# Layer-0 queries of a two-layer transformer block: the head gates folded into the query weights, q rounded straight from PSUM, its rest on VectorE

## The chip, the cores and the metric

The kernel runs on one core of a Trainium2 chip, as one program and one launch. The metric is the device time in microseconds. The engines are TensorE (matrix products, written PE in the profile), VectorE (DVE), ScalarE (ACT), GpSimd (POOL) and SyncE (SP), which issues the DMAs here.

## The reference

Input x is 8 sequences of 512 tokens with 128 channels, float32. Each of two layers normalizes x, and adds an attention and a feed-forward part to it. The part that matters here is the attention of layer 0, with 16 heads of 8 channels:

```python
Q = (x @ wq.T + bq).reshape(b, l, h, hd).transpose(0, 2, 1, 3)
K = (x @ wk.T + bk).reshape(b, l, h, hd).transpose(0, 2, 1, 3)
scores = jnp.einsum('bhqd,bhkd->bhqk', Q, K) / scale        # scale = sqrt(8)
scores = jnp.where(causal[None, None], -1e9, scores)
head_gates = jnp.einsum('bp,bph->bh', policy_w, gates)       # from x's mean over the tokens
scores = scores * head_gates[:, :, None, None]
attn = jax.nn.softmax(scores, axis=-1)
```

A gate is one number for each sequence and head. It multiplies the scores, so it may as well multiply q, or the columns of wq that make that head's q. Layer 0's other part is a channel mix (`W_r`, `W_k`, `W_v` on x and x shifted by one token). Layer 1 has another attention and a feed-forward part with FP4 quantized weights; the change doesn't touch it.

## The kernel before

**Stages.** A front computes, one sequence ("turn") after the other, q, k, v and the channel mix of layer 0 (`layer0_front`). The attention of layer 0 (`attention`) follows on the same queues, then the front and the attention of layer 1. The engines' programs are written out by hand; each engine runs its own list in order, and semaphores (`wait_ge`, `then_inc`) tie them.

**Split of q and k.** The score products run in bf16. q and k are therefore split into three bf16 parts each: the value rounded, the rest rounded, and the rest of that. `qp` and `kp` hold the three parts, in two buffers used by turns. SP stores them to HBM (`store_k`, `store_q`: three DMAs each, L212 and L205) and loads them again as "quads" of heads (`load_quad`, four DMAs, L220).

**q's path.** TensorE multiplies w0's first matrix with xt (the normalized x, transposed) into the PSUM bank ps_q (`queries`, L386). VectorE's `scale_q` (L638) multiplies by the gate of the sequence (qscale, a column, since channels are partitions here) and adds the scaled bias into qf. ScalarE rounds qf to bf16 (`round_q`, L493), GpSimd subtracts (L792, qrest), ScalarE rounds the rest (`round_q_rest`, L497), GpSimd subtracts again (L801). k's path is another: ScalarE rounds from PSUM with the bias (`round_k`, L483), VectorE takes the rest from PSUM (`rest_k`, L628), ScalarE rounds it (L487), VectorE subtracts (`split_k`, L632).

**Order in one turn n of the front.**
- TensorE: keys(n), values(n), channel(n) (L392, needs xk and xr), receptance(n), the transposes of the next x, later_sums(n) (L405 to L409), queries(n−1), feed(n).
- ScalarE: round_q(n−2), round_k(n), copy_values(n), relu, sigmoid, square, copy_xt(n+1) (L473), round_q_rest(n−2), round_k_rest(n), normalize_tiles(n+2) (four instructions), copy_later(n). A round_q also waits until the store of the q two sequences back has landed, as it overwrites that buffer.
- VectorE: gate_mix(n−1) (L645), rest_k(n), in turns 1 to 3 a piece of the FP4 weight quantization (`quantize_weights`, L1300 is its last), mixes(n+1), split_k(n), scale_q(n−1). `mixes` is three instructions of 128x512: the difference of neighbouring tokens (L609), xk (L611) and xr (L612).
- GpSimd: two sums of values (L786, L788), the rest of q(n−2) (L792), x + mix (L797), the last part of q(n−2) (L801).
- SP: store_k(n), then store_q(n−2). Ahead of turn 7's stores it issues the loads of the first three quads.

**Hand-over to the attention.** The attention splits its work into units: five to a quad. For each unit fill_a (L899, L911) writes scores into a ring of three PSUM slots and VectorE reduces them to maxima (`reduce_a`, L1029); then the maxima are split, transposed and placed by DMA (`place_max`, L1247), and fill_b (L928) computes the scores again, less the maxima, for the exponentials (L1117). Twelve units of fill_a run ahead of the first fill_b. Three of them, on both TensorE and VectorE, are already called in the front's last turn (`next(lead)`). After them VectorE has `scale_q(7)`, then the reductions of units 3 to 11, a memset of the PSUM bank that held q (L1090), and unit 12 onwards. SP's queue then holds store_k(7), store_q(5), store_q(6), store_q(7), one more quad of loads, and `place_max`.

Of the kernel before, what the change touches and what calls it, by code (L numbers as in the profile page):

```python
# [10 lines left out]
ALU = mybir.AluOpType  # L11
ACT = mybir.ActivationFunctionType
AX = mybir.AxisListType

P = 128
NB = 8
T = 512
TT = T // P
D = 128
# [223 lines left out]
def layer0_front(nc, sem, a, x, ones, ident, tri, identb, amask, kh, rowb, colb, w0, w1, nlater, gpos, wy, wsc,  # L243
# [5 lines left out]
    with ExitStack() as c:  # L249
# [3 lines left out]
        def bank(name):  # L253
# [17 lines left out]
        qf = sb("qf", [P, T])  # L271
# [11 lines left out]
                 "v_summed bv_ready bv_mm v_ones").split()  # L283
# [32 lines left out]
        def tensor(pe, lead):  # L316
# [64 lines left out]
            def queries(m):  # L381
                if m == 0:
                    pe.wait_ge(s["gates_done"], 1)
                else:
                    pe.wait_ge(s["q_ready"], m)
                nc.tensor.matmul(ps_q[:, :], w0[:, 0, :], xt[:, m % 3, 1:T + 1], start=True, stop=True).then_inc(s["q_mm"], 1)  # L386
# [66 lines left out]
        def scalar(act):  # L453
# [35 lines left out]
            def round_q(m):  # L489
                act.wait_ge(s["q_ready"], m + 1)  # L490
                if m > 1:
                    act.wait_ge(q_stored[stored_by(m - 2)], stored_count(m - 2) + STORED)
                nc.scalar.activation(qp[:, m % 2, 0, :], qf[:, :], ACT.Identity).then_inc(s["q_round"], 1)  # L493
# [72 lines left out]
        def vector(dve, lead):  # L566
# [67 lines left out]
            def scale_q(m):  # L634
                dve.wait_ge(s["q_mm"], m + 1)
                if m > 0:
                    dve.wait_ge(s["q_split"], m)
                nc.vector.tensor_scalar(qf[:, :], ps_q[:, :], qscale[:, m:m + 1], qbias[:, m:m + 1], ALU.mult, ALU.add).then_inc(s["q_ready"], 1)  # L638
# [41 lines left out]
            def gate_scales():  # L680
                dve.wait_ge(s["spread"], 1)
                line.step(nc.vector.tensor_scalar(qscale[:, :], gate_q, RMS8, None, ALU.mult))
                for side in range(2):
                    line.step(nc.vector.tensor_scalar(gpos[:, :, :].rearrange("p b (g r a) -> p b r g a", r=2, a=2)[:, :, side],
                                                      gate_b.rearrange("p (b r g a) -> p b r g a", b=NB, r=2, a=2)[:, :, side],
                                                      -MASKED, None, ALU.mult))
                line.settle()
                nc.vector.tensor_scalar(qbias[:, :], qscale[:, :], colb[:, 0:1], None, ALU.mult).then_inc(s["gates_done"], 1)
                dve.wait_ge(s["gates_done"], 1)
# [62 lines left out]
            for n in range(1, NB + 1):  # L752
# [3 lines left out]
                if n < NB:  # L756
                    if n == 1:
                        quantize_weights(4)
                        gate_softmax()
                    rest_k(n)  # L760
                    if n == 1:
                        quantize_weights(5)
                        gate_scales()
                    if n in (2, 3):
                        quantize_weights(n + 4)
                    if n + 1 < NB:
                        mixes(n + 1)
                    split_k(n)
                if n == NB:
                    for _ in range(3):  # L770
                        next(lead)
                scale_q(n - 1)

        def gpsimd(pool):
# [6 lines left out]
            for n in range(NB + 2):  # L781
# [7 lines left out]
                if n >= 2:  # L789
                    m = n - 2  # L790
                    pool.wait_ge(s["q_round"], 2 * m + 1)
                    nc.gpsimd.tensor_tensor(qrest[:, :], qf[:, :], qp[:, m % 2, 0, :], ALU.subtract).then_inc(s["q_rest"], 1)  # L792
# [5 lines left out]
                if n >= 2:  # L798
# [5 lines left out]
                 "ps_o": (s["q_ready"], NB), "ps_w": (s["mix_ready"], NB), "values": (s["v_ready"], NB), "x": (s["mix_read"], 1)}  # L804
# [945 lines left out]
```

## Time and profile before

| | us |
|---|---|
| median of 3 runs | 845.8 (840.69 to 848.64) |
| the profiled execution | 843.48 |
| its span, first to last instruction | 841.7 |

| engine | busy us in the span | share |
|---|---|---|
| TensorE matmul | 703.7 | 84% |
| VectorE | 685.3 | 81% |
| ScalarE | 535.3 | 64% |
| GpSimd | 427.1 | 51% |

Times are from the profiler's records of one execution. A matmul's end is modelled, and neighbouring records of one engine may overlap a little. TensorE's granted clock was 0.929 of full speed on average; it was at half speed (1.2 of 2.4 GHz) around 40 us and from about 111 to 134 us. The front lasts to about 104 us, the layer-0 attention to about 370 us.

### The profile page before, as it was taken

To read this page: it belongs to the slowest core of one execution; us is meant where nothing else is said; L and a number is where in the kernel's file an instruction comes from. 1 tells how busy PE (TensorE), PEld (TensorE's weight loads), DVE (VectorE), ACT (ScalarE), POOL (GpSimd) and SP (SyncE) were. 2 spreads that over 40 slices of the span, in tenths; PEclk is the share of its full clock that TensorE was granted. 3 is DMA by queue.
4 is the path that set the end of the run, shared out by engine and by line. 5 is a ranking of instruction groups with operands and counts; after the bars stand their busy time and mean duration, and the time that the engine had idled before them with its cause. 6 is when DMAs were issued, how large, how long until landed. Compare 5 with 4: busy or idle time off the path is not lost.

```text
span 841.7 us, 23154 instructions
## 1 busy us (share of the span) xinstructions
PE 703.7 (84%) x9365; PEld 368.0 (44%) x9365; DVE 685.3 (81%) x1014; ACT 535.3 (64%) x814; POOL 427.1 (51%) x944
## 2 busy tenths in 40 slices
PE   3798749999999999967787777765899999999997
PEld 2566514444444444433344444454344444444443
DVE  5877778998998999666888998878898888888871
ACT  2677527777777777844455554541677777777774
POOL 3136536756666665713444344441465565655562
PEclk9999967999999999968899998978699999999998
DMA  7124552221112221000222220151122222221210
GB/s 227 38 100 164 192 184 61 60 58 54 56 55 61 59 61 41 4 0 1 75 76 75 76 76 15 61 173 52 41 61 60 65 62 60 73 71 43 73 36 27
DMA packets 62650, 59.48 MB, mean 71 GB/s; under 512 B 10160, under 2 KB 57808, under 8 KB 62544
## 3 DMA queue, kind: packets, MB, share of 16 engines
q1 hardware_dynamic: 61680, 56.95, 21.6%
q8 instruction: 75, 1.23, 0.6%
q10 hardware_dynamic: 864, 1.05, 0.4%
q14 instruction: 31, 0.25, 0.1%
HBM read 29.92 MB, written 27.26 MB: 68 GB/s over the span
## 4 chain that ended last, share of the span: by engine, by line
PE 34%; DVE 12%; ACT 4%; issue 4%; POOL 2%; DMA 0%; SPq 0%; DVEq 0%; ACTq 0%
PE a_ps_o L944 10%; PE a_ring L928 5%; PE a_ring L899 4%; PE f_ps_r L1377 3%; PE f_ps_g L1392 2%; PE f_ps_u L1393 2%; ACT a_probs L1117 2%; DVE a_nmax L1029 2%; PE f_ps_d L1409 2%; DVE f_hy L1602 1%; POOL f_xy L1300 1%; PE a_ring L982 1%; PE a_ps_w L968 1%; PE a_ring L911 1%; ACT f_act_g L1522 1%
## 5 line engine op out<-in xcount | busy, mean ns | idle before, releaser
L1029 DVE TENSOR_REDUCE a_nmax<-a_ring 128x2 f32<-128x1024 f32 (+3 forms) x448 | 394.4, 914 | 49.3 <-PE a_ring L911 42.4
L1117 ACT ACTIVATE a_probs<-a_ring 128x1024 f32<-128x1024 f32 x320 | 325.6, 1021 | 106.1 <-PE a_ring L928 103.5
L1203 POOL TENSOR_SCALAR_AFFINE_SELECT a_probs<-a_probs 128x256 f32<-128x256 f32 (+1 forms) x448 | 190.4, 439 | 154.6 <-ACT a_probs L1117 153.9
L944 PE MATMUL a_ps_o<-a_probs,a_vh 128*25 128x256 f32 (+2 forms) x2560 | 189.5, 389 | 0.0
L899 PE MATMUL a_ring<-kh,qm 48*64 48x512 bf16 (+3 forms) x2048 | 132.1, 314 | 24.1 <-ACT a_probs L1117 14.7
L928 PE MATMUL a_ring<-qm,kh 51*64 51x512 bf16 (+3 forms) x2048 | 135.0, 319 | 10.0 <-DMA qm<-a_nrows 8.4
L928 PEld LDWEIGHTS a_ring<-qm,kh 51*64 51x64 bf16 x2048 | 42.8, 105 | 112.1 <-issue 62.1
L911 PE MATMUL a_ring<-amask,identb 64*64 64x128 bf16 (+2 forms) x1280 | 84.9, 235 | 0.0
L944 PEld LDWEIGHTS a_ps_o<-a_probs,a_vh 128*25 128x25 f32 x2560 | 53.9, 102 | 59.1 <-POOL a_probs L1203 17.3
L899 PEld LDWEIGHTS a_ring<-kh,qm 48*64 48x64 bf16 x2048 | 52.9, 108 | 59.6 <-ACT a_probs L1117 30.6
L1522 ACT ACTIVATE f_act_g<-f_ps_g 128x352 f32<-128x352 f32 x32 | 14.8, 463 | 62.9 <-PE f_ps_u L1393 62.9
L911 PEld LDWEIGHTS a_ring<-amask,identb 64*64 64x64 bf16 x1280 | 39.3, 111 | 10.3 <-issue 0.5
L1392 PE MATMUL f_ps_g<-f_wg,f_xqt 128*128 128x352 f32 x64 | 27.7, 515 | 17.9 <-DVE f_h L1614 17.7
L1681 POOL TENSOR_TENSOR f_kc<-f_kc,f_ks 128x512 f32<-128x512 f32 x8 | 19.3, 2413 | 40.4 <-DVE f_ks L1591 40.4
L1401 PE MATMUL f_ps_h<-ident,f_hy 128*128 128x128 f32 (+1 forms) x96 | 19.0, 313 | 23.7 <-ACT f_ht L1530 14.4
L1377 PE MATMUL f_ps_r<-f_xt,w 128*128 128x512 f32 x64 | 37.9, 723 | 0.0
L1614 DVE TENSOR_TENSOR f_h<-f_act_g,f_ps_u 128x352 f32<-128x352 f32 x32 | 16.6, 518 | 25.3 <-ACT f_act_g L1522 25.0
L1300 POOL TENSOR_TENSOR f_xy<-f_xy,f_xsc 128x512 f32<-128x512 f32 x8 | 11.1, 1390 | 47.7 <-DVE f_xy L1584 47.7
L786 POOL TENSOR_TENSOR c_vsum<-v_all 128x128 f32<-128x128 f32 x8 | 4.8, 606 | 58.1 <-ACT v_all L477 58.1
L1079 DVE TENSOR_TENSOR x<-x,a_ring 128x512 f32<-128x512 f32 x16 | 11.0, 688 | 27.2 <-PE a_ring L982 27.2
L1300 POOL TENSOR_TENSOR f_hy<-f_hy,f_hsc 128x1408 f32<-128x1408 f32 x8 | 20.7, 2586 | 19.4 <-DVE f_hy L1606 19.4
L1409 PE MATMUL f_ps_d<-f_wd,f_ht 128*128 128x128 f32 (+1 forms) x192 | 29.6, 297 | 0.0
(233 smaller groups left out, 1126.1 us busy)
## 6 DMA issues: line engine op xcount, KB each, us to landing
kh<-k_img SPq DMA_DIRECT2D x128, 96.0 KB, 2.2
qm<-q_img SPq DMA_DIRECT2D x128, 96.0 KB, 2.2
k_img<-kp SPq DMA_DIRECT2D x8, 384.0 KB, 2.4
q_img<-qp SPq DMA_DIRECT2D x8, 384.0 KB, 3.3
q_img<-f_qp SPq DMA_DIRECT2D x8, 384.0 KB, 2.6
k_img<-f_kp SPq DMA_DIRECT2D x8, 384.0 KB, 2.6
x<-in_x SPq DMA_DIRECT2D x8, 256.0 KB, 8.1
k_img<-kp SPq DMA_DIRECT2D x8, 256.0 KB, 2.7
```

Source lines behind the costliest of these rows:

```text
L899: nc.tensor.matmul(ps[64 * half:64 * half + 64, r, at:at + (i + 1) * P], qm[rows, im, ab, i * P + 64 * half:i * P + 64 * half + 64], kh[ro ...
L911: last = nc.tensor.matmul(out, identb[rows, rows], mask, start=False, stop=True, skip_group_check=True)
L928: last = nc.tensor.matmul(ps[64 * half:64 * half + 64, r, at:at + T - j * P], kh[rows, im, ab, j * P + 64 * half:j * P + 64 * half + 64], ...
L944: last = nc.tensor.matmul(ps_o[32 * k:32 * k + OW + VW, c0:c1], vh[:, j, 8 * (m // 2 % 2) + 2 * k + m % 2, :], probs[:, m % 2, v, r, c0 + ...
L1029: nc.vector.tensor_reduce(out, ins, AX.X, ALU.max, negate=True).then_inc(s["a_reduced"], 1)
L1117: nc.scalar.activation(probs[:, m % 2, v, :, :].rearrange("p r t -> p (r t)"), ring[:, SLOT["b", g], :, :].rearrange("p r t -> p (r t)"), ...
L1203: nc.gpsimd.affine_select(diagonal, diagonal, [[0, diagonal.shape[1]], [1, P]], ALU.is_ge, 0.0, base=0, channel_multiplier=-1).then_inc(s[ ...
L1300: return eng.tensor_tensor(b3, b3, bc(sc, 2, QB), ALU.mult)
L1377: nc.tensor.matmul(ps_r[k % 2][:, :], w1[:, k, :], xt[:, :], start=True, stop=True).then_inc(s["r_mm"], 1)
L1392: nc.tensor.matmul(ps_g[:, 0:INNER], xqt[:, t * P:t * P + P], wg[:, 0:INNER], start=True, stop=True)
L1409: done = nc.tensor.matmul(ps_d[:, t * P:t * P + P], ht[0:w, t % 2, k * P:k * P + P], wd[0:w, k, :], start=(k == 0), stop=(k == 2))
L1522: nc.scalar.activation(act_g[:, t % 2, :], ps_g[:, 0:INNER], ACT.Silu).then_inc(s["silu_ready"], 1)
```

## The change

The sequence's head gates, times 1/sqrt(8), are laid out along the free dimension once (`gscale`). For each sequence VectorE multiplies the query weights by them (`scale_weights`, two buffers `wqs`), and TensorE uses the result. ScalarE rounds q straight from ps_q, adding the scaled bias column, and VectorE takes the rest from ps_q too (`rest_q`); GpSimd's subtraction and VectorE's `scale_q` go, and qf with them. ps_q is free for the next sequence when `rest_q` is done, not when `scale_q` is. VectorE's order becomes gate_mix(n−1), rest_k(n), scale_weights(n−1), rest_q(n−2), quantization, mixes(n+1), split_k(n); in the last turn it is gate_mix(7), scale_weights(7), one reduction, rest_q(6), three reductions, rest_q(7).

```diff
@@ tensor: queries(m)
-                    pe.wait_ge(s["q_ready"], m)
-                nc.tensor.matmul(ps_q[:, :], w0[:, 0, :], xt[:, m % 3, 1:T + 1], start=True, stop=True).then_inc(s["q_mm"], 1)
+                    pe.wait_ge(s["q_rest"], m)
+                pe.wait_ge(s["wq_ready"], m + 1)
+                nc.tensor.matmul(ps_q[:, :], wqs[:, m % 2, :], xt[:, m % 3, 1:T + 1], start=True, stop=True).then_inc(s["q_mm"], 1)
@@ scalar: round_q(m)
-                act.wait_ge(s["q_ready"], m + 1)
+                act.wait_ge(s["q_mm"], m + 1)
                 if m > 1:
                     act.wait_ge(q_stored[stored_by(m - 2)], stored_count(m - 2) + STORED)
-                nc.scalar.activation(qp[:, m % 2, 0, :], qf[:, :], ACT.Identity).then_inc(s["q_round"], 1)
+                nc.scalar.activation(qp[:, m % 2, 0, :], ps_q[:, :], ACT.Identity, bias=qbias[:, m:m + 1]).then_inc(s["q_round"], 1)
@@ vector
-            def scale_q(m):
-                dve.wait_ge(s["q_mm"], m + 1)
+            def scale_weights(m):
+                if m >= 2:
+                    dve.wait_ge(s["q_mm"], m - 1)
+                nc.vector.tensor_tensor(wqs[:, m % 2, :].rearrange("p (h d) -> p h d", h=H), w0[:, 0, :].rearrange("p (h d) -> p h d", h=H),
+                                        bc(gscale[:, m, :], 2, HD), ALU.mult).then_inc(s["wq_ready"], 1)
+
+            def rest_q(m):
+                dve.wait_ge(s["q_round"], 2 * m + 1)
                 if m > 0:
                     dve.wait_ge(s["q_split"], m)
-                nc.vector.tensor_scalar(qf[:, :], ps_q[:, :], qscale[:, m:m + 1], qbias[:, m:m + 1], ALU.mult, ALU.add).then_inc(s["q_ready"], 1)
+                nc.vector.scalar_tensor_tensor(qrest[:, :], ps_q[:, :], qbias[:, m:m + 1], qp[:, m % 2, 0, :], ALU.add, ALU.subtract).then_inc(s["q_rest"], 1)
@@ gate_scales
+                line.step(nc.vector.tensor_scalar(gscale[:, :, :].rearrange("p b h -> p (b h)"), gate_b, RMS8, None, ALU.mult))
@@ vector, the turns
+                    scale_weights(n - 1)
+                    if n >= 2:
+                        rest_q(n - 2)
                     if n in (2, 3):
                         quantize_weights(n + 4)
                     if n + 1 < NB:
                         mixes(n + 1)
                     split_k(n)
-                if n == NB:
-                    for _ in range(3):
-                        next(lead)
-                scale_q(n - 1)
+                else:
+                    scale_weights(n - 1)
+                    next(lead)
+                    rest_q(n - 2)
+            for _ in range(3):
+                next(lead)
+            rest_q(NB - 1)
@@ gpsimd
-                if n >= 2:
-                    m = n - 2
-                    pool.wait_ge(s["q_round"], 2 * m + 1)
-                    nc.gpsimd.tensor_tensor(qrest[:, :], qf[:, :], qp[:, m % 2, 0, :], ALU.subtract).then_inc(s["q_rest"], 1)
```

## Rows read from the trace of the kernel before

**Rows 1.** Stretches of time: length, busy us (instructions) by engine, clock, DMA share, GB/s

```profile
50.30:57.67 7.37, 7.37 (x42) 5.16 (x40) 5.73 (x5) 5.97 (x12) 6.27 (x5) 1.00 0.13 46
73.12:82.16 9.04, 7.95 (x42) 5.26 (x41) 6.61 (x8) 6.84 (x14) 5.29 (x6) 1.00 0.49 174
...
109.00:112.80 3.80, 1.26 (x20) 0.45 (x20) 3.77 (x7) 0.00 (x0) 0.00 (x0) 0.77 0.94 324
...
130.00:370.00 240.00, 222.56 (x3953) 105.03 (x3954) 207.27 (x327) 177.61 (x244) 151.10 (x437) 0.98 0.17 48
```

**Rows 2.** ScalarE's waits, 60 to 96 us: total us, times, longest

```profile
ACT qp L493 <- DVE c_qf L638: 7.8, 4, 2.0
```

**Rows 3.** Timeline of one turn: start us, us, engine, line, instruction [idle before]

```profile
77.62 0.80 DVE L638 TENSOR_SCALAR c_qf<-c_ps_q,c_qscale,c_qbias 128x512 f32<-128x512 f32 x1
...
79.69 0.75 DVE L628 SCALAR_TENSOR_TENSOR c_krest<-c_ps_k,colb,kp 128x512 f32<-128x512 f32 x1 [0.68 <-ACT kp L483]
...
81.51 0.62 ACT L473 ACTIVATE c_xt<-c_ps_t 128x512 f32<-128x512 f32 x1
...
82.16 0.72 DVE L609 TENSOR_TENSOR c_moved<-c_xt 128x512 f32<-128x512 f32 x1 [1.72 <-ACT c_xt L473]
82.28 1.73 POOL L797 TENSOR_TENSOR x<-x,c_mix 128x512 f32<-128x512 f32 x1
...
82.91 1.65 DVE L611 SCALAR_TENSOR_TENSOR c_xk<-c_moved,colb,c_xt 128x512 f32<-128x512 f32 x1
...
83.97 1.60 POOL L801 TENSOR_TENSOR qp<-c_qrest,qp 128x512 bf16<-128x512 f32 x1
...
84.48 1.64 DVE L612 SCALAR_TENSOR_TENSOR c_xr<-c_moved,colb,c_xt 128x512 f32<-128x512 f32 x1
...
86.05 0.68 DVE L632 TENSOR_TENSOR kp<-c_krest,kp 128x512 bf16<-128x512 f32 x1
```

**Rows 4.** Timeline of the earlier turns: VectorE and TensorE

```profile
46.20 0.75 DVE L611 SCALAR_TENSOR_TENSOR c_xk<-c_moved,colb,c_xt 128x512 f32<-128x512 f32 x1
...
50.30 1.02 PE L392 MATMUL c_ps_c<-c_xk,w 128*128 128x512 f32 x2
...
53.89 0.93 DVE L609 TENSOR_TENSOR c_moved<-c_xt 128x512 f32<-128x512 f32 x1 [1.57 <-ACT c_xt L473]
...
58.12 1.13 PE L392 MATMUL c_ps_c<-c_xk,w 128*128 128x512 f32 x2 [0.45 <-DVE c_xr L612]
...
68.11 1.13 PE L392 MATMUL c_ps_c<-c_xk,w 128*128 128x512 f32 x2 [0.49 <-DVE c_xr L612]
```

**Rows 5.** VectorE's groups by form, 0 to 100 us: busy, mean ns | idle before

```profile
L1300 DVE TENSOR_TENSOR wy<-wy,wsc 128x1120 f32<-128x1120 f32 x1 | 1.5, 1500 | 0.0
...
L616 DVE TENSOR_SCALAR c_bvb<-ones,colb 128x128 f32<-128x128 f32 x1 | 0.3, 279 | 0.0
```

**Rows 6.** Timeline of the hand-over from the front to the attention

```profile
107.00 11.21 SPq L205 DMA_DIRECT2D q_img<-qp  x9
...
108.33 0.81 DVE L638 TENSOR_SCALAR c_qf<-c_ps_q,c_qscale,c_qbias 128x512 f32<-128x512 f32 x1 [0.28 <-POOL qp L801]
...
109.06 2.41 DVE L1029 TENSOR_REDUCE a_nmax<-a_ring 128x2 f32<-128x768 f32 x3
...
112.87 0.63 ACT L493 ACTIVATE qp<-c_qf 128x512 bf16<-128x512 f32 x1 [6.32 <-DMA q_img<-qp]
...
113.58 1.15 POOL L792 TENSOR_TENSOR c_qrest<-c_qf,qp 128x512 f32<-128x512 f32 x1 [5.36 <-ACT qp L493]
...
120.16 0.48 DVE L1090 MEMSET a_ps_o<- 128x512 f32 x1
120.43 6.20 SPq L1247 DMA_DIRECT2D qm<-a_nrows  x4
123.30 0.14 PEld L928 LDWEIGHTS a_ring<-qm,kh 51*64 51x64 bf16 x4 [5.43 <-DMA qm<-a_nrows]
...
124.51 1.23 DVE L1029 TENSOR_REDUCE a_nmax<-a_ring 128x2 f32<-128x1024 f32 x1 [3.87 <-PE a_ring L911]
```

More of the change, by code:

```diff
@@ L270, in layer0_front @@
         xr, xk = sb("xr", [P, T]), sb("xk", [P, T])
-        qf = sb("qf", [P, T])
+        wqs, gscale = sb("wqs", [P, 2, D]), sb("gscale", [P, NB, H])
         qrest, krest = sb("qrest", [P, T]), sb("krest", [P, T])
@@ L282, in layer0_front @@
                  "r_ready kr_ready ka_ready l_read mix_ready mix_read q_round k_round q_rest k_rest k_split q_split "
-                 "v_summed bv_ready bv_mm v_ones").split()
+                 "v_summed bv_ready bv_mm wq_ready v_ones").split()
         s = {k: sem("c_" + k) for k in names}
@@ L803, in layer0_front @@
         freed = {"ring": (((s["xt_ready"], NB), (s["k_rest"], NB)), ((s["v_ready"], NB), (s["r_ready"], NB)), ((s["kr_ready"], NB), (s["l_read"], NB))),
-                 "ps_o": (s["q_ready"], NB), "ps_w": (s["mix_ready"], NB), "values": (s["v_ready"], NB), "x": (s["mix_read"], 1)}
+                 "ps_o": (s["q_rest"], NB), "ps_w": (s["mix_ready"], NB), "values": (s["v_ready"], NB), "x": (s["mix_read"], 1)}
         return (sync, tensor, scalar, vector, gpsimd), freed
```

## The prediction

> **What bounds the kernel now.** I read three views. The stretches of time come first [rows 1]: TensorE is busy 222.6 us of the 240 us from 130 to 370 us, so the layer-0 attention is TensorE's, and whatever makes it begin earlier moves the end by as much. The change lies in the front ahead of it (0 to about 104 us) and in the hand-over (104 to 123 us). In one turn of the front (73.12 to 82.16 us, one sequence) every engine has idle time: TensorE 7.95 of 9.04 us busy, VectorE 6.61, ScalarE 6.84, GpSimd 5.29. So a chain across engines sets the turn. The waits name its link [rows 2]: ScalarE's first instruction of each turn, the rounding of q, waited 7.8 us in four turns for VectorE's `scale_q`, 1.95 us each.
>
> The timeline of that turn gives the whole chain [rows 3]: `scale_q` is the last of VectorE's queue behind `mixes` and `split_k` (77.62, 0.80 us). ScalarE then works through its queue up to `copy_xt` (81.51 to 82.13); VectorE starts `mixes` at 82.16 with the new xt; xk and xr end at 86.12; `split_k`, `scale_q`, and round again. The period is 9.03 us (73.12 to 82.16 and on; the records of neighbouring VectorE instructions overlap by 0.07).
>
> Inside `mixes` the second and third instruction take 1.65 and 1.64 us [rows 3], and 0.75 us where GpSimd is idle [rows 4]. GpSimd's x + mix starts at 82.28 and lasts 1.73 us, its split of q starts at 83.97 and lasts 1.60. xk ends 0.55 us after the one, xr 0.55 us after the other: each waits for the GpSimd instruction and then runs. Two GpSimd instructions inside `mixes` make it 3.96 us long instead of 2.1.
>
> **What the change does to a turn.** Edit 1, the weights carry the gates: `scale_q` (0.80 us) goes, `scale_weights` comes, a 128x128 product of two SBUF inputs; the nearest row, a 128x128 VectorE instruction, has 0.28 us [rows 5], bounds 0.2 to 0.75 us (the 512-column form [rows 4]). TensorE's q matmul keeps its shape, so nothing there. Before the first turn a 128-column scaling out of PSUM is added once, 0.3 us, where VectorE then waits 2.5 us for xt; nothing.
>
> Edit 2, the rounding reads PSUM: ScalarE's q instruction no longer waits for VectorE but for a matmul of the turn before, finished some 5 us earlier. The 1.95 us of [rows 2] go. Reading PSUM with a bias column is what the k rounding does; its cost is within 0.04 us of the old one, nothing.
>
> Edit 3, the rest on VectorE: the same form is `rest_k`, 0.75 us [rows 3], against 1.15 us on GpSimd [rows 6]. VectorE's turn is thus without 0.80, with 0.28 + 0.75. GpSimd loses 1.15 us, and, more important, its order shifts: x + mix no longer stands behind `qrest`, and VectorE's `gate_mix`, freed from its place behind `scale_q`, comes early; x + mix should be over before `mixes` starts. Only the split of q then falls into `mixes`: 0.72 + 0.75 + 0.75, plus about 0.85 for one wait (3.96 − 2.22 is two waits of 0.87), 3.05 us.
>
> **The new turn, two candidates.** *The chain:* from the channel matmul, which follows xr by 0.06 us, to the start of `mixes` there are 3.59 us when nothing of q is in the way, as the one early turn shows (50.30 to 53.89) [rows 4]. 3.59 + 3.05 + 0.06 = 6.7 us. *TensorE:* 50.30 to 57.67 us is a turn in which it never stopped, 7.37 us [rows 1]; the modelled end of the last matmul overlaps the next start by about 0.1, so 7.2 to 7.4, taken 7.3. TensorE wins: the turn should be 7.3 us, 1.73 us shorter. ScalarE needs no more than its 6.84 busy us, less than 7.3.
>
> **Sum over the front.** Turns 0 and 1 are set by the gates and stay. In turn 2 TensorE was already the bound but for 0.45 us at its end [rows 4]: the channel matmul of turn 3 moves from 58.12 to about 57.5, −0.6. In turn 3 VectorE has a piece of weight quantization in its queue, 1.50 us [rows 5], ahead of `mixes`: from xr's end at 57.4 I add 0.6 + 0.7 + 0.7 + 0.3 + 0.7 + 1.5 and 0.8 for a collision with GpSimd, so `mixes` starts at 62.7 instead of 63.1 and ends, with its 3.3 us, at 66.0; the channel matmul of turn 4 moves from 68.11 [rows 4] to 66.1, −2.0. Turns 4 and 5 give 1.73 each, −5.5 at the channel matmul of turn 6 (80.7). From there to xr's end are 6.64 us by the chain; before they were 8.97 (68.11 and 86.12, each with its turns of 9.03 added, are 86.18 and 95.15): another −2.3. At `split_k(6)`, which releases the store of k, the store of q and the twelve loads on SP's queue, the kernel is **7.8 us** ahead.
>
> **The hand-over.** SP issues the last stores of q from 107.00 us on; the rounding of the last q waits for one of them to land, to 112.87 [rows 6], with the DMA engines 94% busy [rows 1]. All of that is queued behind `split_k(6)` and moves with it. Then the old order was: round, GpSimd's rest 113.58 to 114.73, second rounding, split, store, one quad of loads on SP, `place_max` at 120.43, first fill_b at 123.30 [rows 6]. The rest in 0.75 instead of 1.15 us gives 0.4 back. But here edit 3 adds a wait: `rest_q(7)` stands in VectorE's queue behind four reductions and ahead of those of units 4 to 11, and it can't start before 113.5. Before, `scale_q(7)` stood there at 108.33 and waited for nothing [rows 6]. The units 3 to 11 took 109.06 to 120.06, 1.22 us each, and VectorE then idled 3.87 us before unit 12 at 124.51. Now (in the old clock of time) eight units run from 114.3 to 124.1, memset to 124.6, unit 12 at 124.6: the idle time is used up to the last 0.1 us. The 0.4 us are lost again and the hand-over is worth 0 (bounds −0.5 and +1.5). Beyond 124 us nothing changes.
>
> **Sum:** 843.48 us is the profiled execution's time, its span 841.7; −7.8 gives 835.7. It lies 2.3 us below the median of the three runs (845.8), so against that median I forecast **838 us**, −0.9%.
>
> **A rule weighed.** The rows show that xk waits for the whole of a GpSimd instruction [rows 3]; they don't show whether `scale_weights` will. The Trainium skill (SBUF — State Buffer, section "SBUF: two separate sides") says that the port pair which VectorE and GpSimd share is an exclusive lock, taken by a VectorE instruction with two SBUF inputs against a GpSimd one that reads SBUF. `scale_weights` has two, `rest_q` one. If it can collide, it waits for x + mix, 1.2 us at most (1.73 less the 0.55 in which it waited itself); `mixes` then starts 0.7 us late, its chain becomes 7.4 us instead of 6.7, and the turn 7.4 instead of 7.3: +0.3 us in all. By the clean row it is +0. Both are inside the range.
>
> **Rivals.**
> (a) *The gain is larger.* TensorE's turn is 7.2, the quantization collides with nothing (−0.8), and the hand-over keeps its 0.4 to 0.5 us: −7.8 − 0.3 − 0.8 − 0.5 = −9.4, 836 us, more than 1%. For it: the early turn of TensorE. Against: VectorE's reductions of units 4 to 11. Chance 0.30.
> (b) *The turn stays longer.* x + mix is not over when `mixes` starts, so two waits remain: chain 3.59 + 3.96 + 0.06 = 7.6 us; 1.4 us a turn, 2.8 for two turns, 1.3 in the last, 1.5 in turns 2 and 3: −5.6, 840 us. For it: GpSimd takes values' sums first. Chance 0.17.
> (c) *Slower: VectorE held at `rest_q(7)`.* If the store of q(5) does not land earlier because the DMA engines are full whatever the front does, the landing stays at 112.87 on the clock, and behind it stand 0.63 + 0.75 + 9.8 us to unit 11's end and the memset: unit 12 at 124.6, +0.1, and each us by which the landing is later than 112.8 adds one; 121 would be 1% slower. Place: VectorE's queue; it decides from a landing at 112.8. For it: the 94% busy share. Against: the engines are half idle in the turns (about 0.5 at 73 to 82 us [rows 1]), and the burst starts with `split_k(6)`. Chance 0.07, price +0 to +9: 846 to 855 us.
> (d) *The front is not what starts the attention*, time as before, 845. The queue on SP speaks against it. Chance 0.06.
>
> **How the numbers follow.** My forecast with its own neighbourhood (−6.5 to −8.4) has 0.40. The range takes in (a) and (b) and the 8 us between runs of one kernel shown, in part: 832 to 844. One per cent is 8.5 us, about what can be told from no change. Faster by more: (a) and the upper edge of the forecast, 0.33. Slower by more: a part of (c), 0.05. Within 1%: 0.62.
>
> **What would show it.** Right: xr to xr 7.3 us in turns 4 to 6, TensorE without a wait there; the rounding of q first in ScalarE's turn with no wait; xk or xr, but not both, at 1.6 us; `split_k(6)` near 88 us; VectorE idle before `rest_q(7)` for some 3 us, and next to none before unit 12; the first fill_b near 115. Wrong: turns of 7.6 or more (b), fill_b less than 6 us earlier with `split_k(6)` at 88 (hand-over mispriced, (c)), or a waiting `scale_weights`.

## The result, and the profile after

The time went from 844.38 to 838.49 us (medians of 20 runs each; ratio 0.9922, 95% interval 0.9898 to 0.9946). That is −0.8%, inside the forecast's range of 832 to 844 us, within the 1% to which it gave a chance of 0.62, and 0.5 us from the 838 us forecast. The profiled execution took 835.18 us, its span is 833.4. Its 8.3 us less than before are not all the change's, so both executions are divided at landmarks that any order of the front has in common: the start of turn 2's `mixes` (ahead of every instruction that the change speeds up), the end of `split_k(6)`, the first fill_b, layer 1's first latent matmul (the first matrix product of its front), layer 1's first fill_b, the end.

| stretch | before | after | difference | forecast |
|---|---|---|---|---|
| start to turn 2's `mixes` | 45.48 | 46.65 | +1.17 | 0 |
| to the end of `split_k(6)` | 50.28 | 42.18 | **−8.10** | −7.8 |
| to the first fill_b of layer 0 | 27.54 | 29.43 | **+1.89** | 0 |
| to layer 1's first latent matmul | 249.80 | 249.76 | −0.04 | 0 |
| to layer 1's first fill_b | 220.53 | 217.38 | −3.15 | 0 |
| to the end | 248.07 | 248.00 | −0.07 | 0 |

The first +1.17 stands already at turn 1's `mixes` (29.32 and 30.55 us) and moves from execution to execution. The −3.15 lies in layer 1, whose code is the same; it is taken up below. The change's own part is the second and third line, −6.2 us. Medians and ratios, here and below, are of fast executions; one experiment, the early transposition, also had two slow ones (842.37 us, and 1076.15 us at a granted clock of 0.555), which are left out. The engines' totals fit: VectorE 685.3 to 682.5, GpSimd 427.1 to 413.9, TensorE the same.

```profile
span 833.4 us, 23163 instructions
...
PE 703.6 (84%) x9365; PEld 370.0 (44%) x9365; DVE 682.5 (82%) x1023; ACT 536.0 (64%) x814; POOL 413.9 (50%) x936
```

Stretches of after (length, busy us and instructions by engine, clock, DMA share, GB/s): two turns of the front, and the beginning of the hand-over.

```profile
74.16:88.58 14.42, 14.42 (x83) 10.44 (x82) 11.60 (x16) 12.19 (x26) 6.73 (x8) 1.00 0.62 220
...
96.00:106.60 10.60, 6.22 (x74) 3.06 (x74) 5.51 (x8) 1.32 (x2) 1.15 (x1) 0.66 0.88 297
```

In two turns (74.16 to 88.58 us) TensorE is busy 14.42 of 14.42 us, where it was busy 7.95 of 9.04 [rows 1]. The turn is TensorE's now, 7.21 us. The next group is one such turn, from after's timeline (start us, us, engine, line, instruction, idle before). It answers to [rows 3].

```profile
76.36 1.27 POOL L807 TENSOR_TENSOR x<-x,c_mix 128x512 f32<-128x512 f32 x1
...
77.13 0.59 ACT L474 ACTIVATE c_xt<-c_ps_t 128x512 f32<-128x512 f32 x1
77.75 0.69 DVE L610 TENSOR_TENSOR c_moved<-c_xt 128x512 f32<-128x512 f32 x1 [1.08 <-ACT c_xt L474]
78.31 1.16 POOL L811 TENSOR_TENSOR qp<-c_qrest,qp 128x512 bf16<-128x512 f32 x1 [0.68 <-ACT qp L498]
78.48 1.53 DVE L612 SCALAR_TENSOR_TENSOR c_xk<-c_moved,colb,c_xt 128x512 f32<-128x512 f32 x1
79.94 0.74 DVE L613 SCALAR_TENSOR_TENSOR c_xr<-c_moved,colb,c_xt 128x512 f32<-128x512 f32 x1
81.37 1.02 PE L393 MATMUL c_ps_c<-c_xk,w 128*128 128x512 f32 x2
81.40 0.69 ACT L494 ACTIVATE qp<-c_ps_q,c_qbias 128x512 bf16<-128x512 f32 x1 [0.64 <-DMA q_img<-qp]
...
83.76 0.74 DVE L645 SCALAR_TENSOR_TENSOR c_qrest<-c_ps_q,c_qbias,qp 128x512 f32<-128x512 f32 x1
```

GpSimd's x + mix (76.36 to 77.63) is over when `mixes` starts at 77.75. Its split of q falls on xk, which takes 1.53 us and ends 0.54 us after it; xr has its clean 0.74. The rest of q on VectorE is the last row, 0.74 us. xr ends at 80.68 and the channel matmul starts at 81.37, 0.69 us later and without a wait: VectorE has slack. The row at 81.40 shows what I had not expected: the rounding of q waits for a DMA, the store of q(2) out of the same buffer.

The hand-over, from after's timeline. It answers to [rows 6].

```profile
99.96 10.87 SPq L205 DMA_DIRECT2D q_img<-qp  x9
...
105.87 0.69 ACT L494 ACTIVATE qp<-c_ps_q,c_qbias 128x512 bf16<-128x512 f32 x1 [5.81 <-DMA q_img<-qp]
106.59 0.75 DVE L645 SCALAR_TENSOR_TENSOR c_qrest<-c_ps_q,c_qbias,qp 128x512 f32<-128x512 f32 x1 [2.95 <-ACT qp L494]
...
112.06 0.92 SPq L220 DMA_DIRECT2D qm<-q_img  x2
...
113.98 0.64 PE L909 MATMUL a_ring<-kh,qm 48*64 48x384 bf16 x8 [0.36 <-DVE a_nmax L1039]
...
114.75 0.30 PE L968 MATMUL a_ps_w<-identb,a_nparts 128*48 128x128 bf16 x1
...
115.09 0.27 ACT L1135 ACTIVATE a_nrows<-a_ps_w 48x128 bf16<-48x128 bf16 x1 [7.09 <-PE a_ps_w L968]
...
115.38 6.21 SPq L1257 DMA_DIRECT2D qm<-a_nrows  x4
...
118.26 0.64 PE L938 MATMUL a_ring<-qm,kh 51*64 51x512 bf16 x4 [3.21 <-DMA qm<-a_nrows]
...
119.47 1.23 DVE L1039 TENSOR_REDUCE a_nmax<-a_ring 128x2 f32<-128x1024 f32 x1 [1.28 <-PE a_ring L921]
```

The rounding of q(7) came 7.0 us earlier (112.87 to 105.87), its rest takes 0.75 instead of 1.15 us, SP is done with the quads' loads at 112.98. But `place_max` starts only at 115.38. What it waits for is the transposition of the maxima (L968, 114.75), and that stands in TensorE's queue behind the last fill_a (113.98).

### The profile page after: what moved, and what is told of

The parts are those of the page before. It is cut to its first block, busy times and chain, and to the rows that moved or that the text cites. A ratio compares the mean times of both kernels' runs of the same rounds, so it can differ in the third digit from the quotient of the medians.

```text
span 833.4 us, 23163 instructions
## 1 busy us (share of the span) xinstructions
PE 703.6 (84%) x9365; PEld 370.0 (44%) x9365; DVE 682.5 (82%) x1023; ACT 536.0 (64%) x814; POOL 413.9 (50%) x936
## 4 chain that ended last, share of the span: by engine, by line
PE 34%; DVE 12%; ACT 4%; issue 4%; POOL 2%; DMA 0%; SPq 0%; DVEq 0%; ACTq 0%
PE a_ps_o L954 10%; PE a_ring L938 5%; PE a_ring L909 4%; PE f_ps_r L1387 2%; PE f_ps_g L1402 2%; PE f_ps_u L1403 2%; ACT a_probs L1127 2%; DVE a_nmax L1039 2%; PE f_ps_d L1419 2%; DVE f_hy L1612 1%; POOL f_xy L1310 1%; PE a_ring L992 1%; PE a_ps_w L978 1%; PE a_ring L921 1%; ACT f_act_g L1532 1%
## 5 line engine op out<-in xcount | busy, mean ns | idle before, releaser
L1184 POOL TENSOR_TENSOR a_nparts<-a_nmax,ones 128x16 bf16<-128x16 f32 x64 | 14.2, 221 | 34.7 <-DVE a_nmax L1054 16.6
```

## The experiments

All times are given with the ratio to the kernel before, which ran beside each on the same chip. "Front" is turn 2's `mixes` to the end of `split_k(6)`, "hand-over" from there to the first fill_b; before has 50.28 and 27.54 us, after 42.18 and 29.43. The lengths are those of one profiled execution of each kernel. Theory A for the hand-over: VectorE's wait at `rest_q(7)` holds the reductions, these hold the ring's slots and so the last fill_a, and these hold the transposition behind them. The rival: the landing of the store, the loads and the DMA queue set the hand-over, whatever the order on VectorE.

### The hand-over

**The rest of q(7) two units later** (in after):

```diff
-            for _ in range(3):
+            for _ in range(5):
                 next(lead)
             rest_q(NB - 1)
```

> The kernel after, but VectorE reduces six units (not four) before rest_q(7). Theory A (the 1.9 us that the hand-over lost are VectorE's wait at rest_q(7), which holds the reductions of units 4 to 8, behind them TensorE's fill of unit 11, and behind that in TensorE's queue the transpose of the first maxima): two reductions of 1.2 us move into the wait, the transpose comes 2.4 us earlier, place_max is then held by SP's own queue, and the first fill_b comes 2.3 us earlier (69.3 us after the start of turn 2's mixes instead of 71.6); time -2 us, 836.5. Theory B (the store's landing and the DMA engines set the hand-over): rest_q(7) can't begin earlier, so nothing changes: 71.6 and 838.5.

Measured: 836.39 us, ratio 0.9906 [0.9879, 0.9934]; hand-over 27.24 instead of 29.43. From its timeline:

```profile
105.94 0.75 DVE L645 SCALAR_TENSOR_TENSOR c_qrest<-c_ps_q,c_qbias,qp 128x512 f32<-128x512 f32 x1 [0.54 <-ACT qp L494]
...
112.37 6.20 SPq L1257 DMA_DIRECT2D qm<-a_nrows  x4
...
115.24 0.64 PE L938 MATMUL a_ring<-qm,kh 51*64 51x512 bf16 x4 [3.89 <-DMA qm<-a_nrows]
```

VectorE waits 0.54 instead of 2.95 us and `place_max` comes 3.0 us earlier on the clock (0.8 of them were there at turn 2's `mixes`). A holds for the hand-over: the loss is 2.2 us and gone with two units moved ahead.

Most of it is lost again behind the hand-over, though. From the first fill_b to layer 1's first latent matmul this execution takes 251.59 us and after 249.76, so of the 2.2 us layer 1 begins only 0.4 us earlier after turn 2's `mixes` (320.98 against 321.37). One reason is TensorE's granted clock. It was at its lower level (0.50) when fill_b began and back at 1.00 from 130.2 us in after, and from 129.3 us here: 11.9 and 14.1 us behind the first fill_b. The ten us that begin 10 us behind it, in after and then here:

```profile
128.26:138.26 10.00, 9.65 (x177) 4.03 (x173) 8.55 (x13) 7.12 (x10) 5.32 (x17) 0.90 0.21 56
```

```profile
125.24:135.24 10.00, 9.65 (x161) 3.91 (x157) 7.70 (x11) 6.27 (x9) 4.90 (x15) 0.80 0.15 43
```

At the end of the layer-0 attention the clock was again at 0.50, for 17.0 us here (354.6 to 371.6) and 13.6 in after (358.9 to 372.5). How much of the 1.8 us each of the two stretches took is not shown.

**The transposition earlier in TensorE's queue** (in after), with VectorE's wait left as it is:

```diff
+                if a == 8:
+                    transpose_max(0)
                 yield
-            transpose_max(0)
```

> The kernel after with one instruction moved in TensorE's queue, in both attentions: the transpose of the first quad's maxima stands behind fill_a of unit 8, not of unit 11. Theory A (place_max is late because that transpose stands in TensorE's queue behind fills that wait for VectorE's reductions, which wait behind rest_q(7)): place_max comes at the end of SP's own queue instead of 2.4 us behind it, the first fill_b 69.3 to 69.8 us after the start of turn 2's mixes instead of 71.6, time -2 us or a little more, as layer 1 may gain too. Theory B (the reductions themselves or the landing of the stores are what fill_b waits for): no earlier fill_b, 71.6.

Measured: 839.30 us, 0.9925 [0.989, 0.996]; hand-over 27.34, front 42.79. The first fill_b comes 70.13 us after turn 2's `mixes`, where 69.3 to 69.8 had been expected, for the front is 0.6 us longer than after's. From its timeline:

```profile
111.57 0.30 PE L968 MATMUL a_ps_w<-identb,a_nparts 128*48 128x128 bf16 x1
...
113.35 6.24 SPq L1258 DMA_DIRECT2D qm<-a_nrows  x4
...
116.25 0.64 PE L938 MATMUL a_ring<-qm,kh 51*64 51x512 bf16 x4 [1.09 <-DMA qm<-a_nrows]
```

The transposition is over at 111.87, and now SP's queue, still issuing loads, sets `place_max`. So it was TensorE's queue that passed VectorE's wait on: 2.1 us come back without touching that wait. The total does not show it. The layer-0 attention behind the first fill_b takes 250.58 us against after's 249.76 (the clock was back at 1.00 from 130.1 us only, 13.9 us behind the first fill_b), and the stretch from layer 1's first fill_b to the end 248.69 against 248.00. Layer 1 begins 0.7 us earlier after turn 2's `mixes` than in after (320.71 against 321.37). Its front then has 223.4 us against 217.4 (see below).

**A third buffer for q's parts** (in after): `qp` gets three buffers, and a rounding waits for the store three sequences back.

```diff
-        qp = sb("qp", [P, 2, 3, T], BF16)
+        qp = sb("qp", [P, 3, 3, T], BF16)
...
-                if m > 1:
-                    act.wait_ge(q_stored[stored_by(m - 2)], stored_count(m - 2) + STORED)
+                if m > 2:
+                    act.wait_ge(q_stored[q_by(m - 3)], q_count(m - 3) + STORED)
```

> The kernel after with three buffers for the parts of q, so that round_q(m) waits for the store of q(m-3), not of q(m-2). Theory A: ScalarE's waits for landed stores go (0.6 and 1.3 us in turns 5 and 6, 1.8 and 5.8 in the hand-over), rest_q(7) follows the fourth reduction without a wait (2.95 us now), and the first fill_b comes some 3 us earlier (68.5 us after turn 2's mixes start instead of 71.6); the turns of the front don't change (7.2 to 7.4 us), since the short waits lie beside TensorE. Time -3 us, 835.5. Theory B (the DMA engines are full in the hand-over, whatever waits for them): place_max stays behind the stores on SP's queue and fill_b comes less than 1 us earlier.

Measured: 836.97 us, 0.9902 [0.9866, 0.9937]; front 41.60, hand-over 26.31. From its timeline:

```profile
99.79 0.69 ACT L504 ACTIVATE qp<-c_ps_q,c_qbias 128x512 bf16<-128x512 f32 x1 [1.50 <-PE c_ps_q L397]
...
101.78 0.74 DVE L655 SCALAR_TENSOR_TENSOR c_qrest<-c_ps_q,c_qbias,qp 128x512 f32<-128x512 f32 x1
...
107.31 0.92 SPq L220 DMA_DIRECT2D qm<-q_img  x2
...
110.56 6.26 SPq L1267 DMA_DIRECT2D qm<-a_nrows  x4
...
113.48 0.64 PE L948 MATMUL a_ring<-qm,kh 51*64 51x512 bf16 x4 [3.25 <-DMA qm<-a_nrows]
```

The rounding of q(7) waits for TensorE alone, the rest of q(7) for nothing. The turns are the same to 0.02 us (7.20, 7.61, 7.41, 7.21, 7.20), so the roundings' waits for a landed store in turns 6 and 7 don't set the turns. Of the 0.6 us less in the front 0.34 lie behind the last channel matmul and may be theirs. SP is free at 108.23, `place_max` waits until 110.56: the loads are early and the queue of fill_a, reductions and transposition is what is left. Here the clock was back 11.7 us behind the first fill_b, the layer-0 attention takes its 249.68 us, and layer 1 begins 3.8 us earlier than in after: the whole gain arrives.

**Both** (third buffer, early transposition).

> The kernel after with three buffers for q's parts and the early transpose of maxima. Theory A: with the third buffer alone the first fill_b came 67.9 us after turn 2's mixes start, held by the transpose behind fill 11 (place_max at 110.6, SP's queue free at 108.2); with the transpose early it should come at 65.7 to 66.2. Time 4 to 6 us below after, 833 to 835. Theory B: the reductions (one each 1.2 us) hold the ring's slots and fill_b comes at 67.5 or later.

Measured: **834.97 us, 0.9872 [0.9835, 0.9909]**; front 41.46, hand-over 23.89. From its timeline:

```profile
106.74 0.30 PE L978 MATMUL a_ps_w<-identb,a_nparts 128*48 128x128 bf16 x1
...
108.66 6.23 SPq L1268 DMA_DIRECT2D qm<-a_nrows  x4
...
111.55 0.64 PE L948 MATMUL a_ring<-qm,kh 51*64 51x512 bf16 x4 [1.23 <-DMA qm<-a_nrows]
```

With both queues cleared the first fill_b stands at 111.55 us (118.26 in after): 6.3 us less from turn 2's `mixes`, more than the 3.7 and 1.5 us of the two alone. At layer 1's first latent matmul 5.4 us are left of them. It is the version with the lowest ratio, though its interval overlaps after's.

**The third buffer in the kernel before**, to see that the landing was an old cost:

> The kernel before with three buffers for q's parts and nothing else. Theory A (in the old order the wait for the landed store, 6.3 us, holds round_q(7), the last parts of q, and with them SP's queue and place_max): place_max and the first fill_b come 3 to 5 us earlier (73 to 75 us after turn 2's mixes start instead of 77.8), the turns stay at 9.03; time -3 to -4 us, 840. Theory B (VectorE had no wait there, so the landing cost nothing in the old order): 77.8 and 844.

Measured: 842.31 us, 0.9963 [0.9927, 0.9999]; turns 9.03 as before, hand-over 24.91 instead of 27.54. The time came out 1.4 us (medians) to 3.1 us (ratio) below before, where 3 to 4 had been expected, and the first fill_b 75.2 us after turn 2's `mixes` instead of 73 to 75: a little less than A said. The landed store cost before 2.6 us in the hand-over and nothing in the turns.

### The turn

Theory A: the 1.8 us that a turn lost are the wait for `scale_q` (cleared by edits 1 and 2) and one of the two GpSimd instructions in `mixes` (edit 3). The rival: one of the two alone made the turn long.

**Later roundings** (in before): ScalarE's `round_q(n-2)` behind `copy_xt(n+1)`, so that it no longer heads the turn.

```diff
-                if n >= 2:
-                    round_q(n - 2)
                 ...
-                    round_q_rest(n - 2)
+                    round_q(n - 2)
                 ...
+                if n >= 2:
+                    round_q_rest(n - 2)
```

> The kernel before with one thing moved: on ScalarE round_q(n-2) stands behind copy_xt(n+1), and round_q_rest(n-2) behind normalize_tiles, so that nothing of the turn's chain waits for scale_q. Arithmetic, GpSimd and VectorE as before. Theory A (the chain scale_q, ScalarE's queue, copy_xt, mixes set the turn): the turn falls from 9.03 to about 3.6 + 4.0 + 0.1 = 7.6 us, with two GpSimd instructions still inside mixes; time -4 to -6 us. Theory B (GpSimd's part in mixes is what made the turn long): the turn stays above 8.5 us.

Measured: 841.61 us, 0.9988 [0.9958, 1.0018]; front 48.80, the turn 8.55 us. **A miss** for A, which expected 7.6; B's "above 8.5" came, but its reason is not shown by that, and the next experiment tests it. ScalarE's waits from 60 to 96 us (total, times, longest), and then its timeline:

```profile
ACT c_r L515 <- DVE c_mix L646: 4.6, 4, 1.2
```

```profile
77.33 1.64 DVE L633 TENSOR_TENSOR kp<-c_krest,kp 128x512 bf16<-128x512 f32 x1
78.89 0.80 DVE L639 TENSOR_SCALAR c_qf<-c_ps_q,c_qscale,c_qbias 128x512 f32<-128x512 f32 x1
79.61 0.68 DVE L646 TENSOR_TENSOR c_mix<-c_ps_f,c_r 128x512 f32<-128x512 f32 x1
80.38 0.60 ACT L515 ACTIVATE c_r<-c_ps_r 128x512 f32<-128x512 f32 x1 [1.16 <-DVE c_mix L646]
```

`scale_q` was on a second path that I had not named: it also stands ahead of `gate_mix`, and ScalarE's sigmoid waits for `gate_mix` to free its buffer. With the first wait gone, this one took its place.

**The second path cleared as well** (in the kernel just shown): `scale_q` behind `gate_mix`.

```diff
                     gate_mix(n - 1)
+                if n >= 2:
+                    scale_q(n - 2)
                 ...
-                scale_q(n - 1)
+                    scale_q(n - 1)
```

(The last line stands inside `if n == NB:`, the last turn.)

> The kernel of e3 (before, round_q late on ScalarE) with one more thing moved: VectorE runs gate_mix(n-1) ahead of scale_q(n-2), not behind it. In e3 the turn fell only to 8.55 us, and ScalarE's sigmoid waited 1.16 us a turn for gate_mix, which stood behind split_k and scale_q. Theory A' (scale_q sat on two paths of the turn, one through round_q and one through gate_mix and the sigmoid; the change cleared both): with both cleared the turn is 3.6 + 4.0 + 0.1 = 7.7 us at most 7.9, and the first fill_b comes 72 to 74 us after turn 2's mixes start (e3: 76.4). Theory B' (it is GpSimd's two instructions in mixes that keep the turn above 8.4): 8.4 to 8.6 again.

Measured: 839.84 us, 0.9945 [0.9912, 0.9978]; front 46.87, the turn 7.84, and the sigmoid waits 0.44 instead of 1.16 us. So an order of the old instructions alone, with all of GpSimd's instructions kept, gives 1.2 of the 1.8 us a turn; no gate in the weights is needed for that. B' (8.4 to 8.6 again) is out.

```profile
85.21 0.60 ACT L515 ACTIVATE c_r<-c_ps_r 128x512 f32<-128x512 f32 x1 [0.44 <-DVE c_mix L646]
```

**A GpSimd instruction put back** (in after), in the place of its old rest of q, with a result that nothing uses:

```diff
+                if n >= 2:
+                    nc.gpsimd.tensor_tensor(spare[:, :], v_all[:, n - 2, :], v_all[:, n - 2, :], ALU.subtract).then_inc(s["spare"], 1)
+                    pool.wait_ge(s["spare"], n - 1)
```

> The kernel after with a 128x512 subtraction of two SBUF inputs on GpSimd, into a tile that nobody reads, in the place where GpSimd's rest of q stood (ahead of x + mix). So GpSimd keeps its old load, all else is as after. Theory A (the turn of 7.2 to 7.4 us needs x + mix to be over when mixes starts): x + mix now starts 1.2 us later and collides, two GpSimd instructions fall into mixes again, and the turn becomes 7.6 to 8.0 us; the first fill_b comes 1.5 to 4 us later (73 to 75.5 us after turn 2's mixes start). Theory B (only ScalarE's wait mattered; GpSimd's load is beside it): the turn stays at 7.2 to 7.4 and fill_b at 71.6.

Measured: 843.85 us, 0.998 [0.9952, 1.0008]; front 44.25 (+2.07), hand-over 29.63; turns of 7.79, 8.12, 7.31, 7.29 and 8.17 (after: 7.21, 7.61, 7.40, 7.21, 7.21). In the first and the last of them both GpSimd instructions are inside `mixes` again, in the second (8.12) only one is. The last:

```profile
85.62 1.69 POOL L811 TENSOR_TENSOR x<-x,c_mix 128x512 f32<-128x512 f32 x1
...
86.21 1.65 DVE L613 SCALAR_TENSOR_TENSOR c_xk<-c_moved,colb,c_xt 128x512 f32<-128x512 f32 x1
...
87.28 1.60 POOL L815 TENSOR_TENSOR qp<-c_qrest,qp 128x512 bf16<-128x512 f32 x1
...
87.79 1.64 DVE L614 SCALAR_TENSOR_TENSOR c_xr<-c_moved,colb,c_xt 128x512 f32<-128x512 f32 x1
```

The added instruction takes 1.04 us of GpSimd's time (2.12 in the first of these turns), and nothing waits for its result; it costs 2 us of the front. In the two turns with two collisions that is by where it puts the next two instructions; the third long turn is not taken apart.

**Edit 3 alone** (in before): GpSimd's rest of q removed, `rest_q` on VectorE from qf, the last one behind four reductions as in the change; `scale_q` stays. (This `rest_q` has two SBUF inputs; the change's has one, and one from PSUM.)

> The kernel before with edit 3 alone: VectorE takes the rest of q (from qf, two SBUF inputs) where the change puts it, GpSimd doesn't; scale_q stays. In the last turns rest_q(6) stands ahead of the three reductions, rest_q(7) behind a fourth. Theory A: ScalarE still waits for scale_q at the head of its turn; mixes has one GpSimd instruction in it instead of two, 3.1 us for 4.0, so the turn falls from 9.03 to about 8.1 us, -0.9 a turn; the hand-over loses about 2 us to VectorE's wait at rest_q(7). Time -2 to -4 us. Theory B (the wait is everything): the turn stays at 9.0, and the time is 0 to 2 us longer than before.

Measured: 847.55 us, 1.0042 [1.0019, 1.0065]; front 47.59 (−2.7), hand-over 29.76 (+2.2). The turn is 8.46, where I expected 8.1 and the rival 9.0, because the rounding still waits:

```profile
85.24 0.63 ACT L493 ACTIVATE qp<-c_qf 128x512 bf16<-128x512 f32 x1 [1.74 <-DVE c_qf L644]
...
111.07 0.69 DVE L638 TENSOR_TENSOR c_qrest<-c_qf,qp 128x512 f32<-128x512 f32 x1 [4.41 <-ACT qp L493]
```

The time is a miss for both theories (A −2 to −4 us, B 0 to +2). In the hand-over edit 3 alone loses 2.2 us, so it accounts for all of the change's 1.9. By the two lengths this kernel should have been 0.5 us faster; its ratio says 3.5 us slower. That had to be settled.

### The time that no landmark of the change explains

The same kernel again:

> The kernel of e4 again: its time was 847.6 us, 3.9 above before, while its layer 0 was no longer (first fill_b 77.35 us after turn 2's mixes start, before 77.82). Theory A (the rest lies in layer 1's front, whose clock pattern differs between executions and isn't tied to the edit): a new set of runs has its median within 2 us of before's. Theory B (for this program the slow pattern is met in nearly all executions): again 846 to 849, and the stretch of layer 1's front again near 224 us in the profile.

Measured: 848.14 us, 1.0028 [1.0001, 1.0055]; turn 2's `mixes` to fill_b 77.53 us (77.35 the first time, 77.82 before). The excess repeats, as B said, and is not in the part that was changed. Layer 1's front had 224.3 and 225.0 us, against 220.5 in before. Here are windows that begin 100 us after its first latent matmul, in after, in the kernel with the rest two units later (the second row of each goes on to the end of that front), and in edit 3 alone; columns as above:

```profile
468.02:528.02 60.00, 45.97 (x197) 27.16 (x197) 53.21 (x74) 31.34 (x67) 26.09 (x15) 0.93 0.22 79
528.02:585.40 57.38, 36.03 (x271) 25.71 (x270) 48.84 (x62) 20.10 (x47) 18.26 (x19) 0.77 0.25 84
```

```profile
466.83:526.83 60.00, 44.53 (x191) 27.32 (x191) 50.96 (x71) 29.86 (x66) 24.95 (x14) 0.91 0.22 79
526.83:591.10 64.27, 41.08 (x277) 27.59 (x277) 51.96 (x65) 21.52 (x48) 20.56 (x20) 0.78 0.22 75
```

```profile
472.40:532.40 60.00, 44.54 (x191) 27.33 (x191) 50.94 (x71) 29.87 (x66) 24.94 (x14) 0.91 0.22 79
```

The last two, different kernels that start layer 1 at different times, agree in every column to a few hundredths, and their fronts are 224.3 us both; after has 217.4 with the same instructions. The mean granted clock of the 60 us shown is 0.93 in after and 0.91 in the other two. It is 0.91 in before too, whose front has 220.5 us. Then an idle piece of nine memsets on VectorE, 1.35 us, was put between the layers, in before and in edit 3 alone:

```diff
+                for _ in range(9):
+                    line.step(nc.vector.memset(diff[:, :], 0.0))
+                    line.settle()
```

> The kernel before with nine tiny VectorE instructions in a chain (about 1 us) between layer 0 and layer 1's front, which shift all that follows by that much and change nothing else. The profiles so far show the stretch from layer 1's first latent matmul to its first fill_b at 216.2 to 224.3 us for the same code, with different runs of granted clock in its last 100 us. Theory A (which clock pattern layer 1's front meets depends on chance alone): the time rises by the pad, 1 us, 844.7. Theory B (it depends on where in time the stretch begins): the median moves by another amount, up to 4 us either way, as e4's did (+3.9 us with a front 0.5 us shorter).

Measured in before: 844.97 us, 1.0004 [0.9976, 1.0031]; layer 1's front 219.1 instead of 220.5. The median is 1.1 us above before's, as A said (the pad adds itself), but the interval is too wide to exclude B.

> The kernel of e4 and e11 with the pad of e8 between the layers (1.35 us there). The two executions of that kernel have layer 1's front at 224.3 and 225.0 us, four others have 216 to 220.5, and its median is 3.9 to 4.4 us above before's while its layer 0 is 0.3 to 0.5 us shorter. Theory A (the length of layer 1's front hangs on when it begins, through TensorE's granted clock): the shift moves it to another pattern, and the median falls, to 842 to 846, in spite of the pad. Theory B (something fixed in this program makes layer 1's front long): the pad adds itself, 849 to 850.

Measured with edit 3 alone: **842.89 us, 0.9964 [0.9939, 0.9989]**: 1.35 us of added work, and some 5 us faster. Layer 1's front has 220.65 us.

The intervals of the two runs of edit 3 alone (1.0019 to 1.0065 and 1.0001 to 1.0055) and of the one with the pad lie apart, so a small shift ahead of layer 1, or something that comes with it, moved the time by more than itself. In the profiled executions layer 1's front took between 216 and 225 us for the same instructions, up to 9 us, more than this change is worth. Executions of one kernel differ by as much: before's 20 went from 840.38 to 849.41 us.

What decides the length stays open. The time at which the front begins does not order the lengths: the five executions that begin between 372.4 and 374.0 us have 224.3, 220.65, 220.5, 216.2 and 225.0 us in order of their start, while the first and the last of these are one kernel. Nor does the mean granted clock over the front: it was 0.872 in the one of 225.0 us, 0.871 in the one of 216.2, 0.861 in after (217.4) and 0.881 in before with the pad (219.1). Where in the front the slow stretches fell, or where the pad put the instructions that follow, was not tested.

## Why the prediction was right, and where it was not

**The sum, term by term.** The intervals between the channel matmuls give each:

| term | forecast | measured |
|---|---|---|
| `mixes` of turn 2 to its channel matmul | 0 | +0.48 |
| turn 2 | −0.6 | −0.61 |
| turn 3 | −1.4 | −2.38 |
| turns 4 and 5 | −3.46 | −3.47 |
| channel matmul 6 to the end of `split_k(6)` | −2.3 | −2.12 |
| hand-over | 0 | +1.89 |
| sum | −7.8 | −6.2 |

**The bound of the new turn was right.** The chain of 6.7 us stayed below TensorE's 7.3 (measured 7.21, with no wait of TensorE), and both parts of the price are seen: 1.2 us for the cleared waits (9.03 to 7.84), and the other 0.6, down to TensorE's own 7.21, with GpSimd's instruction out of `mixes`. Edit 3 alone, which takes that instruction out and leaves the waits, gives the same 0.6 (9.03 to 8.46). Rival (b), two collisions left, did not come; the experiment that puts an instruction back shows that it was 1.04 us of GpSimd's time away, in two of five turns.

**The name of the cause was incomplete.** I read ScalarE's wait for `scale_q` [rows 2] as the link. The later rounding showed a second path through the same instruction, over `gate_mix` to the sigmoid. The change clears both, so the number held; a change that clears the first alone gives 0.5 us a turn instead of 1.2.

**Turn 3 was mis-sized by 1.0 us.** I added the quantization's 1.50 us, a collision of 0.8 us and `mixes` of 3.3 us to get 8.6. The turn took 7.61. From its timeline:

```profile
61.55 2.15 DVE L1310 TENSOR_TENSOR wy<-wy,wsc 128x1120 f32<-128x1120 f32 x1
...
63.62 1.64 DVE L610 TENSOR_TENSOR c_moved<-c_xt 128x512 f32<-128x512 f32 x1
```

The quantization did collide (2.15 us where I had 2.3), but it started 2.65 us after xr's end (58.90) and not 3.0: `mixes` starts 4.72 us after that end instead of 5.3. `mixes` is 3.10 us long instead of 3.3. And the channel matmul stood 0.26 us behind xr in the turn before and 0.05 in this one; I had charged nothing for that slack. 0.58, 0.20 and 0.21 make the 0.99. The +0.48 us of the first line is no part of the change: the same length differs by 0.5 us between two executions of edit 3 alone (4.88 and 5.41 us), in a kernel without `scale_weights`.

**The hand-over is the step that failed.** "The idle time is used up to the last 0.1 us" priced VectorE's queue alone, and with it rival (c) at +0.1. VectorE was in fact never late for unit 12: it idled 1.28 us there. Late was `place_max`, by TensorE's queue: the transposition of the first maxima stands behind the fill_a of unit 11, this waits for a ring slot that the reduction of unit 8 frees, and that stands behind the 2.95 us wait for `rest_q(7)`. The bound of +1.5 was too low as well. Three experiments agree on the hand-over: the wait moved (−2.2), the transposition moved (−2.1), the landing removed (−3.1). The premise that whatever makes the attention begin earlier moves the end by as much held for the change (249.80 and 249.76 us behind the first fill_b), but of the first two of these gains only 0.4 and 0.7 us reached layer 1 (in the second the front was 0.6 us longer as well).

**The rounding waits after all**, 0.64 and 1.30 us in two turns, for the store two sequences back. I had said "with no wait". In a shorter turn the store has less time. It costs nothing, for TensorE is the bound.

**The rule weighed.** With GpSimd's x + mix under way, `scale_weights` takes 1.35 us; clean it takes 0.28 us (at 52.65 us):

```profile
68.41 1.28 POOL L807 TENSOR_TENSOR x<-x,c_mix 128x512 f32<-128x512 f32 x1
68.49 1.35 DVE L638 TENSOR_TENSOR c_wqs<-w,c_gscale 128x128 f32<-128x128 f32 x1
```

It ends 0.15 us after GpSimd's. This is what the Trainium skill (SBUF — State Buffer, section "SBUF: two separate sides") says of the exclusive lock between a VectorE instruction with two SBUF inputs and a GpSimd one that reads SBUF; the trace agrees. It happened in one turn, which took 7.39 instead of 7.21 us, so it cost 0.2 us at most, within what was set aside; in the next two turns the instruction took 0.46 and 0.47 us. `rest_q`, with one input from PSUM, takes 0.74 or 0.75 us wherever it stands in the rows shown.

**The total fits better than its steps.** The forecast started from 845.8, the median of three runs; with 20 runs before is at 844.4. From there −7.8 would have given 836.6, and the measured −6.2 gives 838.2. An error of 1.4 us in the start and one of 1.6 in the sum cancelled. Rivals (a) and (c) can be set beside that: the larger gain of (a) needed a hand-over that gives something back, and (c) had the right place, VectorE at `rest_q(7)`, with the wrong way on from it.

**Of the signs:** xr to xr 7.2 to 7.4 us, `split_k(6)` at 88.8, a wait of 2.95 us ahead of `rest_q(7)`, one long instruction in `mixes`: as said. A rounding without wait, VectorE without idle time before unit 12 and fill_b near 115 (118.26, of it 1.17 from the start): not as said. Two of the signs of being wrong came as well: a fill_b less than 6 us earlier (5.04) with `split_k(6)` near 88, named for a mispriced hand-over, and a waiting `scale_weights`, in one turn.

## What to carry to other kernels

Before a wait is credited to an instruction, follow every path through that instruction: with one of two cleared, the other takes over. When an edit puts a wait at the head of an in-order queue, don't stop at that engine's idle time: list what the held instructions release, and what stands behind it in the queues of the other engines. Then follow the gain to the end: here 2.2 us won at a hand-over were 0.4 us one stage later. And a change worth less than one per cent is read from the lengths between landmarks around it, since the rest of the kernel may move by more.

## What the runs showed of the hardware

- Layer 1's front took 216 to 225 us for the same instructions in 14 profiled executions; 1.35 us of idle work ahead of it made one kernel 5 us faster (848.14 to 842.89 us, ratios 1.0028 and 0.9964) and another no faster. Neither its start nor its mean granted clock orders these lengths.
- Starting the layer-0 attention earlier did not always bring TensorE's full clock earlier: with the first fill_b at 118.26, 116.25 and 115.24 us the granted clock was 1.00 from 130.2, 130.1 and 129.3 us on; with 113.48 and 111.55 from 125.2 and 125.5.
- 1.04 us of work on an engine that is busy half of the time cost 2 us of the front; in two turns it moved the next two instructions of that engine onto two VectorE instructions, which then took 1.65 and 1.64 us (after, at 78.48 and 79.94 us: 1.53 and 0.74).
- Each store of q is three DMAs (384, 256 and 128 KB), and these landed 3.3, 3.3 and 3.5 us after their issue in the median; with two buffers and turns of 7.2 us the rounding still waited up to 1.3 us for one, and 5.8 us in the hand-over, where the DMA engines are 88% busy.
